# Exponentials of 512 columns in place of 1024, and the elu stage without its second buffer

## What was changed

The exponentials are issued after every round, over the 512 columns just written, and the waits and the ring's indices follow in steps of one round. In the memory stage the elu of a group stands directly before the matmuls of that group, in the single buffer `sqg`.

```diff
-                        w0 = [t_exp.get((prs[1], (tc - 2) // 2)), t_bias,
+                        w0 = [t_exp.get((prs[1], tc - 2)), t_bias,
                               war_arena_p2]
...
-                        if tc % 2 == 1:
-                            km = tc // 2
-                            for st in range(2):
-                                j = prs[st]
-                                wslot = t_av.get((j, 2 * km - 7))
-                                if wslot is None and i2 > 0:
-                                    wslot = t_av.get((j - 2, 2 * km + 9))
-                                t_exp[(j, km)] = P.do(
-                                    "s", lambda e, j=j, km=km, st=st:
-                                    e.activation(A_etm[:, st * 4 + km % 4, :],
-                                                 sbank[st][0:128, 0:1024],
-                                                 AF.Exp, bias=bias_s[:, j:j + 1],
-                                                 scale=0.125),
-                                    waits=[ttSB, t_bias, wslot,
-                                           war_arena_p2], relax=True, inc=True)
+                        for st in range(2):
+                            j = prs[st]
+                            wslot = t_av.get((j, tc - 8))
+                            if wslot is None and i2 > 0:
+                                wslot = t_av.get((j - 2, tc + 8))
+                            t_exp[(j, tc)] = P.do(
+                                "s", lambda e, j=j, tc=tc, st=st, half=half:
+                                e.activation(A_et[:, st * 8 + tc % 8, :],
+                                             sbank[st][0:128, half:half + 512],
+                                             AF.Exp, bias=bias_s[:, j:j + 1],
+                                             scale=0.125),
+                                waits=[ttSB, t_bias, wslot,
+                                       war_arena_p2], relax=True, inc=True)
...
-                                waits=[t_exp[(j, tca // 2)],
+                                waits=[t_exp[(j, tca)],
...
-            sqgbufs = [sqg[:].rearrange("p a s -> p a s") if False else sqg,
-                       lnstage[:, 0, :].rearrange("p (a s) -> p a s", s=512)]
...
-            emit_elu(0)
-            for qg in range(4):
-                sq = sqgbufs[qg % 2]
-                tv_elu = tv_elu_q[qg]
+            for qg in range(4):
+                tv_elu = None
+                for ch in range(2):
...
...
-                    if fc == 0 and qg < 3:
-                        emit_elu(qg + 1)
...
-                war_sqg2[qg % 2] = tt_den_last
+                war_sqg = tt_den_last
```

More of the change, by code:

```diff
@@ L396, in build_nc @@
         war_sqg = None
-        war_sqs_p2 = [None]
+        war_sqs_p2 = None
         war_downbanks = [None, None, None, None]
@@ L513, in build_nc @@
                 war_rsrow[1] = t_rsB
-            war_exp_A = t_exp[(30, 7)]
-            war_exp_B = t_exp[(31, 7)]
+            war_exp_A = t_exp[(30, 15)]
+            war_exp_B = t_exp[(31, 15)]
             rtslots = [pAB[:, 0:128], pAB[:, 512:640],
@@ L534, in build_nc @@
             tt_den_last = None
-            last_exp = t_exp[(31, 7)]
+            last_exp = t_exp[(31, 15)]
             last_avt = t_av[(31, 15)]
             war_memb = t_rcp_sub[3]
-            sqgbufs = [sqg[:].rearrange("p a s -> p a s") if False else sqg,
-                       lnstage[:, 0, :].rearrange("p (a s) -> p a s", s=512)]
[L540 to L544, removed]
-                sq = sqgbufs[qg % 2]
+            for qg in range(4):
                 tv_elu = None
                 for ch in range(2):
+                    sqsv = sqs[:].rearrange("p (a s) -> p a s", s=512)
                     tvm = P.do("v", lambda e, qg=qg, ch=ch, p=p: e.tensor_scalar(
@@ L551, in emit_elu @@
                         scalar1=0.0, scalar2=None, op0=ALU.min),
[L552 to L555, removed]
+                        waits=[war_sqs_p2], inc=True)
+                    tse = P.do("s", lambda e, qg=qg, ch=ch: e.activation(
+                        sqg[:, 2 * ch:2 * ch + 2, :], sqsv[:], AF.Exp),
+                        waits=[tvm, war_sqg], inc=True)
                     tvm2 = P.do("v", lambda e, qg=qg, ch=ch, p=p: e.tensor_scalar(
@@ L560, in emit_elu @@
                         waits=[tse], inc=True)
-                    war_sqs_p2[0] = tvm2
-                    tv_elu = P.do("v", lambda e, ch=ch, sq=sq: e.scalar_tensor_tensor(
-                        out=sq[:, 2 * ch:2 * ch + 2, :], in0=sq[:, 2 * ch:2 * ch + 2, :],
+                    war_sqs_p2 = tvm2
+                    tv_elu = P.do("v", lambda e, ch=ch: e.scalar_tensor_tensor(
+                        out=sqg[:, 2 * ch:2 * ch + 2, :], in0=sqg[:, 2 * ch:2 * ch + 2, :],
                         scalar=-1.0, in1=sqsv[:], op0=ALU.add, op1=ALU.add),
                         waits=[tse, tvm2], inc=True)
-                tv_elu_q[qg] = tv_elu
-            emit_elu(0)
-            for qg in range(4):
-                sq = sqgbufs[qg % 2]
-                tv_elu = tv_elu_q[qg]
                 for fc in range(4):
@@ L574, in build_nc @@
                     for i4 in range(4):
-                        ttm = P.do("t", lambda e, fc=fc, i4=i4, sq=sq: e.matmul(
+                        ttm = P.do("t", lambda e, qg=qg, fc=fc, i4=i4: e.matmul(
                             pAB[0:128, 0:512], mem4[:, i4, fc * 128:(fc + 1) * 128],
-                            sq[:, i4, :], start=(i4 == 0), stop=(i4 == 3)),
+                            sqg[:, i4, :], start=(i4 == 0), stop=(i4 == 3)),
                             waits=[tv_elu, t_mem, war_memb] if i4 == 0 else [],
@@ L583, in build_nc @@
                     t_mm_evac[qg * 4 + fc] = war_memb
-                    if fc == 0 and qg < 3:
-                        emit_elu(qg + 1)
                 for sub in range(4):
                     for i4 in range(4):
-                        tt_den_last = P.do("t", lambda e, qg=qg, sub=sub, i4=i4, sq=sq: e.matmul(
+                        tt_den_last = P.do("t", lambda e, qg=qg, sub=sub, i4=i4: e.matmul(
                             pAB[0:128, 512 + qg * 4 + sub: 512 + qg * 4 + sub + 1],
-                            sq[:, i4, sub * 128:(sub + 1) * 128],
+                            sqg[:, i4, sub * 128:(sub + 1) * 128],
                             mnorm[:, i4:i4 + 1], start=(i4 == 0), stop=(i4 == 3)),
@@ L594, in build_nc @@
                             inc=(i4 == 3))
-                war_sqg2[qg % 2] = tt_den_last
-            war_lnst2[0] = war_sqg2[1]
+                war_sqg = tt_den_last
             tvd1 = P.do("v", lambda e: e.reciprocal(denr[:], pAB[:, 512:528]),
```

## The program it belongs to

```
q, k, v = x @ Wq.T, x @ Wk.T, x @ Wv.T
probs   = softmax(einsum(qh, kh) / 8)
a_dot   = einsum(probs, vh)
sigma_q = elu(q)                                  # per group of 512 of the 2048 columns
a_mem   = sigma_q @ memory / (sigma_q @ memory_norm)
out     = a_dot * (1 - w) + a_mem * w             # w = sigmoid(memory_weight)
x = x + out
x = x + ((silu((ln(x) @ w_gate) * s_gate) * ((ln(x) @ w_up) * s_up)) @ w_down) * s_down
```

## Baseline

| | us |
|---|---|
| median of 2 runs (lowest, highest) | 3887.23 (3869.85, 3904.6) |
| the profiled execution's own time | 3874.04 |
| span of its slowest core (of all cores: 3827.0 to 3872.5) | 3872.5 |
| PE busy | 2742.4 |
| ACT busy | 870.5 |
| DVE busy | 650.8 |
| attention, scores into pAB: idle before them, released by ACT (L444) | 389.2 |
| attention, exponentials, both tensors: busy (L466) | 285.2 + 283.3 |

### One profiled run, no edit

One profiled execution on the slowest core, in us unless ns is written; L12 is line 12 of the kernel. 1 busy time (PEld: TensorE's weight loads), 2 busy tenths in 40 slices (PEclk: granted clock), 3 DMA queues, 4 the chain that ended last, 5 costly groups with the idle time before them and its releaser, 6 DMA issues.

```text
span 3872.5 us, 39648 instructions; the slowest of 8 cores (3827.0 to 3872.5 us)
## 1 busy us (share of the span) xinstructions
PE 2742.4 (71%) x14265; PEld 1348.5 (35%) x14265; DVE 650.8 (17%) x1689; ACT 870.5 (22%) x1127; POOL 554.8 (14%) x1055
## 2 busy tenths in 40 slices
PE   3677465666654688876887766666447987689988
PEld 1222121111111477325772211111116773267732
DVE  3332431000015300002000000000261000110000
ACT  1000104555530122002220045455202220022200
POOL 0000000000000122331223300000001224312233
PEclk8888686665655799998999966566558899978987
DMA  4122220000000377995779900000005669956799
GB/s 105 55 49 38 65 82 18 3 3 2 2 2 1 127 255 251 383 380 179 261 261 381 378 14 3 2 3 3 2 1 177 237 239 383 376 177 237 248 380 349
DMA packets 161908, 591.69 MB, mean 153 GB/s; under 512 B 20920, under 2 KB 23096, under 8 KB 157368
## 3 DMA queue, kind: packets, MB, share of 16 engines
q0 software_dynamic: 151344, 552.14, 42.0%
q1 hardware_dynamic: 10376, 37.01, 2.8%
HBM read 325.23 MB, written 8.39 MB: 86 GB/s over the span
## 4 chain that ended last, share of the span: by engine, by line
PE 49%; DMA 18%; ACT 14%; DVE 11%; issue 7%; DVEq 1%; POOL 0%; ACTq 0%; SPq 0%; POOLq 0%
ACT arena L466 12%; DMA warena<-wd 10%; PE pAB L677 10%; PE pAB L686 9%; PE pAB L444 6%; DMA warena<-wg 5%; PE pE L478 4%; PE pAB L290 4%; PE pCD L290 4%; PE pF L478 3%; PE pCD L726 3%; DMA warena<-wu 2%; DVE stat L193 1%; PE pT L232 1%; PE pAB L575 1%
## 5 line engine op out<-in xcount | busy, mean ns | idle before, releaser
L677 PE MATMUL pAB<-ln_fm,warena 128*128 128x256 bf16 x4096 | 523.4, 285 | 92.7 <-DMA warena<-wg 52.4
L444 PE MATMUL pAB<-q_fm,k_fm 64*128 64x512 bf16 x512 | 260.0, 529 | 392.7 <-ACT arena L466 389.2
L686 PE MATMUL pAB<-ln_fm,warena 128*128 128x256 bf16 x4096 | 518.0, 283 | 12.2 <-DMA warena<-wu 9.2
L677 PEld LDWEIGHTS pAB<-ln_fm,warena 128*128 128x128 bf16 x4096 | 402.8, 101 | 197.2 <-issue 136.5
L667 POOL DMA_DIRECT2D warena<-wg x256 | 135.2, 528 | 2292.6 <-PE pAB L677 2008.3
L686 PEld LDWEIGHTS pAB<-ln_fm,warena 128*128 128x128 bf16 x4096 | 413.1, 101 | 79.1 <-issue 18.8
L726 PE MATMUL pCD<-warena,arena 128*128 128x512 bf16 x1024 | 321.7, 396 | 128.0 <-DMA warena<-wd 103.4
L466 ACT ACTIVATE arena<-pAB,bias_s 128x1024 bf16<-128x1024 f32 x256 | 285.2, 1114 | 532.6 <-PE pCD L451 380.6
L721 POOL DMA_DIRECT2D warena<-wd x512 | 270.3, 529 | 421.4 <-PE pF L726 255.8
L478 PE MATMUL pE<-arena,v_tm 128*65 128x512 bf16 x512 | 298.1, 582 | 0.0
L444 PEld LDWEIGHTS pAB<-q_fm,k_fm 64*128 64x128 bf16 x512 | 46.0, 98 | 713.5 <-issue 713.5
(11 more groups left out here) (112 smaller groups left out, 1738.3 us busy)
## 6 DMA issues: line engine op xcount, KB each, us to landing
warena<-wd POOLq DMA_DIRECT2D x512, 512.0 KB, 6.0
warena<-wg POOLq DMA_DIRECT2D x256, 512.0 KB, 3.5
warena<-wu POOLq DMA_DIRECT2D x256, 512.0 KB, 4.3
xstage<-x SPq DMA_DIRECT2D x16, 1024.0 KB, 4.9
warena<-wqt POOLq DMA_DIRECT2D x16, 512.0 KB, 5.2
x<-x SPq DMA_DIRECT2D x8, 1024.0 KB, 11.9
y<-x SPq DMA_DIRECT2D x8, 1024.0 KB, 4.2
warena<-wkt POOLq DMA_DIRECT2D x8, 512.0 KB, 5.2
```

The costliest lines, as they stand in the source:

```text
L444: e.matmul(pAB[0:128, half:half + 512], k_fm[0:64, kc, tc * 128:(tc + 1) * 128], q_fm[0:64, i2, p * 512:(p + 1) * 512], start=True, stop=True,
L677: ttg = P.do("t", lambda e, it=it, wb=wb, c=c: e.matmul(pA[0:128, 0:256], wgb[wb][:, c, :], ln2_fm[:, c, 0:256], start=(c == 0), stop=(c = ...
L686: ttu = P.do("t", lambda e, it=it, wb=wb, c=c: e.matmul(pB[0:128, 0:256], wub[wb][:, c, :], ln2_fm[:, c, 0:256], start=(c == 0), stop=(c = ...
```

## Expected

The prediction took the alternation of TensorE and ScalarE as the bound, and the slower engine once they overlap. It summed 3887 - 330 (attention) + 15 (elu) to about 3570 us and predicted 3565 us, 3480 to 3650.

## On the chip

The edit saved 10.9% of the run time.

The changed kernel takes 0.891 of the time before (95% interval 0.8866 to 0.8955). The profiled execution took 3451.3 us (before 3874.04 us). Executions in which a die ran at a lower clock than in the others are left out of the ratio, but they pull the plain median of all runs up to 3484.22 us. The forecast, 3565 us with 3480 as its lower end, had the direction, but the gain of 423 us between the two profiled spans is larger than the range allowed.

What follows compares the result with a forecast made beforehand.

Steps and rivals of the forecast that it cites:

- The mechanism: Attention stage: exponentials start after every round on one bank half while scores fill the other; the slower engine sets the round.
- two prices for ScalarE: Attention stage: a 512-wide exponential takes about 0.69 us, about 0.59 us each back to back, 1.2 us per round.
- the round of 1.35 us: Attention stage: 1.35 us per round, TensorE taken between 1.54 us at the lower clock and roughly half at the higher.
- The refill between head pairs: Attention stage: about 1.6 us of refill per head pair, added to its 16 rounds.
- a pass: Attention stage: one head pair, 16 rounds and the refill, takes 23.2 us; 32 of them take 742 us.
- the old stages: Attention stages before the change: 2 x 545 = 1090 us less about 15 us of lead-in and tail.
- the start: Whole kernel before the change: 3887 us, from which the forecast subtracts and adds its terms.
- The elu half: Memory stage: elu chain back in front of its matmuls; six matmul-and-evacuation groups of 2.8 us come back, about 15 us slower.
- The forecast's other side: Attention stage: scores and exponentials still alternate, about 2.3 us per round, 512 times, kernel about 4040 us; slower given 0.02.

## Looking back

### Why the gain was larger than forecast

**The main cause.** Before, scores and exponentials of the attention stage alternated: 1024-wide exponentials waited until both halves of the score banks were full, and the next scores waited until both exponentials were done. The change lets scores fill one half while ScalarE reads the other. This overlap is the cause of the gain: the two attention stages fell from 543.5 and 540.5 us to 328 us each, 428 us together, and with the same small exponentials but with scores made to wait for the round just before, they took 574 us each. With the attention half of the change alone the kernel took 0.8885 of the time before, so nothing else was needed.

**The mechanism was forecast rightly**, that the two engines overlap and the slower one sets the round, with its two prices for ScalarE. A 512-wide exponential was put at 0.69 us: the first two after a wait of ScalarE measure 0.69 and 0.68 us. In an unbroken run the recorded durations grow (their mean is 0.73 us), but the starts stay 0.56 to 0.58 us apart, where 0.59 us was forecast, and the starts set the round. The Trainium skill's page "ScalarE: Activation LUTs" (section "What ACT_TABLE_LOAD costs") states 280 ns + 0.833 ns per column with a bias operand and some 93 ns of overlap back to back; that would be an estimate of 0.71 us and 0.61 us. The first exponentials after a wait and the distance of the starts are a little below that, the mean duration of 0.73 us a little above; the measurement decides.

**The step that failed was the round of 1.35 us.** In a round 128 keys are scored for two heads and their exponentials taken. The forecast saw that ScalarE needs 1.2 us for it and TensorE 1.54 us at the lower clock and about half at the higher (0.88 us when measured alone, with half of each exponential left out), and put the round in between, because the attention stage before had a mean granted clock of 0.62. But that clock belonged to the waiting that the change removes. After it the stage is granted 0.85, most rounds run at the higher level (2.4 GHz) and take ScalarE's 1.15 us, and only some rounds of a pass take 1.54 us, at the lower level (1.2 GHz). In the kernel before, with matmuls that nothing reads put into TensorE's waits, the clock was 1.00 in both stages, in place of 0.60 and 0.62: what the engine did in its waits decided the clock. The Trainium skill's page "TensorE: Matmul & The Clock Gate" (section "What's actually happening") says that "the default state is throttled, and activity releases the throttle"; with that, the traces agree: more matmuls in the waits, and the grant rose from 0.60 to 1.00. The refill between head pairs was put at 1.6 us and is 0.97 us of idle time of ScalarE. Together, a pass (one pair of heads, 16 rounds) was put at 23.2 us and took 328 / 16 = 20.5 us, which less the 0.97 us is 1.22 us per round in the mean; 742 us were forecast for the two stages and 656 us measured. These 86 us are most of the 115 us by which the forecast of 3565 us lies above the 3450 us measured. Another 9 us come from the old stages, put at 1075 us where core 3 shows 1084 us, and 16 us from the start: the forecast set out from 3887.23 us, the median of two runs, where ten runs have 3871.36 us.

**How much is clock, how much overlap.** The clock by itself is the smaller part: with the alternation kept and the clock at 1.00, the two stages lost 108 us of the 428 us. The other 320 us need the overlap. The two are not independent, as the overlap is also what keeps TensorE working and so at the higher clock, and the split depends on the order in which they are taken. An estimate from the rows: with overlap but at the lower clock throughout, 256 rounds of 1.54 us would make a stage of about 400 us, two of them 284 us less than before, and the clock would then give the other 144 us. No run shows that order; in both the overlap is the larger part.

**ScalarE is the new bound.** It is busy for 93% of the stage, and with half of each exponential left out the stage fell to 259 us at unchanged TensorE work. Faster scores, a better clock or a shorter refill could give at most about what ScalarE still waits for scores, 43 us over both stages.

**The elu half was forecast rightly**: about 15 us were to come back, six matmul groups at 2.8 us that had run beside elu chains (17 us by these figures), and with the old memory stage put into the changed kernel a stage took 59.8 us against 65.6 and 66.1 us, 12 us in both. Working a group ahead hid little, because the program puts the evacuation of the next matmul group (VectorE's copy of its result) behind the whole elu chain. In the kernel before, the matmuls of one such group ended at 1148.28 + 1.87 = 1150.15 us, and its evacuation began only at 1155.40 us, right behind the last step of the chain:

```profile
1148.28 1.87 PE L575 MATMUL pAB<-sqg,mem_s 128*128 128x512 bf16 x4 [0.94 <-DVE arena L580]
...
1154.00 1.23 DVE L562 SCALAR_TENSOR_TENSOR lnstage<-lnstage,sqs 128x1024 bf16<-128x1024 bf16 x1
1155.40 0.69 DVE L580 CAST arena<-pAB 128x512 bf16<-128x512 f32 x1 [0.17 <-DVE lnstage L562]
```

**The forecast's other side**, scores and exponentials that still alternate, with 4040 us, did not come. With the alternation forced by a wait a round took 2.13 us, where 2.3 us was forecast, and the kernel 3980 us, so its price was about right and only its condition was missing.

### What to carry to other kernels

When two engines wait for each other in every step and neither is busy for most of the stage, first look for a wait that could be moved one buffer further. Here the stage then cost little more than its slower engine, ScalarE, busy for 93% of it, and the added fixed costs of the smaller instructions, 63 us of ScalarE's time, were cheap beside the 428 us gained. Don't carry the mean clock of a stage that waits over to one that doesn't: price the round at both clock levels, and if the other engine is slower at the higher level, its time is the likelier one.

### What the hardware showed unexpectedly

Work that nothing reads made the kernel faster: 1792 additional matmuls in the waits of the kernel before brought its attention stages from 542 to 488 us, because all of TensorE's other matmuls there then ran at the higher clock. And inside the changed stage the clock still falls once in most passes, after the few rounds at the start of a pair of heads that have scores but no value matmuls, before which TensorE waited 0.7 to 1.3 us. It costs little there, as ScalarE sets the round: a round at the lower clock costs 0.39 us more, for a few rounds of a pass.
